# Fifteen small second loads of the weights beside a running stream

## What was changed

SyncE issues 15 more transfers. Transfer k (1 to 15) copies k rows, of 128 + 8k columns of 4 bytes, from `w_pairs` to the place in `w32` where the same values already are. They go out in groups of at most four after the landing signals of rounds 1 and 2, and a wait for all of them stands at the end of SyncE's program.

```diff
+        again = sem("weights_landed_again")
...
                 for slot in range(2):
                     sp.wait_ge(landed[RING - 2 + slot], 16 * i + 16)
                     sp.sem_inc(begin[slot], 1)
+
+                    if i == 0 and slot == 1:
+                        sp.wait_ge(product_mm, len(GROUPS))
+                    if i >= 1:
+                        at = 2 * (i - 1) + slot
+                        for k in range(4 * at + 1, min(4 * at + 5, 16)):
+                            lo = 256 * (k - 1)
+                            sp.dma_start(w_flat[0:k, lo:lo + 128 + 8 * k], w_pairs[0:k, lo:lo + 128 + 8 * k]).then_inc(again, 16)
...
             for i in range(2):
                 sp.wait_ge(out_done[i], 16)
+            sp.wait_ge(again, 16 * 15)
```

## The program it belongs to

```python
rate_emb = emb_rate[rate_idx]                                   # 2048 x 64
genre_emb    = (genre_idx    @ W_genre.T)    / genre_idx.sum(1)     # 25 columns
director_emb = (director_idx @ W_director.T) / director_idx.sum(1)  # 2186 columns
actors_emb   = (actors_idx   @ W_actor.T)    / actors_idx.sum(1)    # 8030 columns
feats = concatenate((rate_emb, genre_emb, director_emb, actors_emb), axis=1)
y = feats @ W_lin.T + b_lin                                     # 2048 x 64, f32
```

## Where the time went without the edit

| What | Value |
|---|---|
| median time | 212.16 us (212.09 to 212.37) |
| profiled execution: its own time | 212.36 us |
| its span in the profile | 210.6 us |
| TensorE matmul busy | 157.0 us (75%) |
| VectorE busy | 139.4 us (66%) |
| stream queue's packets, share of 16 transfer engines | 95.1% |

### Its profile

How to read it: one execution, slowest core, us unless ns; L and a number is a source line. 1 busy time by engine, 2 the same in 40 slices (tenths; PEclk the granted TensorE clock), 3 DMA queues, 4 the chain that set the end, 5 groups by cost and what they waited for, 6 DMA issues and landing times.

```text
span 210.6 us, 3540 instructions
## 1 busy us (share of the span) xinstructions
PE 157.0 (75%) x1484; PEld 139.2 (66%) x1484; DVE 139.4 (66%) x198; ACT 20.4 (10%) x38; POOL 20.6 (10%) x43
## 2 busy tenths in 40 slices
PE   0799985999996686777585669865585977685974
PEld 0489975999995575666485558755475866575852
DVE  1612899999998737585573748567373856747994
ACT  2152783000000000000000000000000000000043
POOL 7200000121111111100111110101124000000000
PEclk9996697899999889999789996999889699799998
DMA  7999999999999999999999999999999999999991
GB/s 192 301 324 215 216 216 218 217 212 216 215 216 217 218 214 216 216 214 218 216 216 218 218 214 216 216 212 216 218 216 218 217 216 214 216 212 211 210 246 23
DMA packets 6087, 45.43 MB, mean 216 GB/s; under 512 B 832, under 2 KB 1216, under 8 KB 2112
## 3 DMA queue, kind: packets, MB, share of 16 engines
q0 software_dynamic: 5360, 41.95, 95.1%
q1 hardware_dynamic: 720, 3.39, 4.2%
HBM read 86.76 MB, written 0.52 MB: 414 GB/s over the span
## 4 chain that ended last, share of the span: by engine, by line
DMA 63%; PE 4%; DVE 2%; POOL 1%; issue 1%; ACT 0%; ACTq 0%; SPq 0%; DVEq 0%; POOLq 0%
DMA ring<-x_stream 63%; PE acts L475 3%; DVE seen L389 1%; POOL ring L244 1%; ACT junk L281 0%; DVE sums_dg L354 0%; DVE seen L432 0%; DVE out_sb L366 0%; DVE sums_act L354 0%; PE products L552 0%; DVE inv_dg L353 0%; DVE wide L435 0%; ACTq L66 0%; DVE out_sb L380 0%; SPq L186 0%
## 5 line engine op out<-in xcount | busy, mean ns | idle before, releaser
L389 DVE TENSOR_TENSOR seen<-seen,ring 128x2560 uint32<-128x2560 uint32 x30 | 84.7, 2824 | 47.8 <-DMA ring<-x_stream 47.3
L475 PE MATMUL acts<-w_parts,ring 128*128 128x193 bf16 x1008 | 98.1, 257 | 19.2 <-DMA ring<-x_stream 16.1
L475 PEld LDWEIGHTS acts<-w_parts,ring 128*128 128x128 bf16 x1008 | 91.0, 102 | 24.0 <-DMA ring<-x_stream 18.7
L475 PE MATMUL dirgen<-w_parts,ring 128*128 128x193 bf16 (+1 forms) x304 | 36.1, 268 | 25.4 <-DMA ring<-x_stream 17.3
L475 PEld LDWEIGHTS dirgen<-w_parts,ring 128*128 128x128 bf16 (+1 forms) x304 | 27.9, 104 | 33.1 <-DMA ring<-x_stream 18.8
L221 POOL DMA_DIRECT2D ring<-x_stream x30 | 16.0, 545 | 132.1 <-PE acts L475 83.4
L281 ACT ACTIVATE junk<-ring,minus_one 128x1536 bf16<-128x1536 uint16 (+1 forms) x2 | 2.3, 1148 | 168.4 <-DMA ring<-x_stream 168.4
L354 DVE TENSOR_REDUCE sums_dg<-dirgen 128x128 f32<-128x384 f32 x16 | 8.6, 538 | 0.0
L332 DVE TENSOR_TENSOR w_parts<-w_rest,w_parts 128x512 bf16<-128x512 f32 (+1 forms) x11 | 7.0, 646 | 0.1
L264 ACT CAST w_parts<-w_rest 128x512 bf16<-128x512 f32 (+1 forms) x11 | 6.5, 592 | 2.1 <-DVE w_rest L341 2.1
L341 DVE TENSOR_TENSOR w_rest<-products,w_parts 128x512 f32<-128x512 f32 x4 | 2.7, 690 | 5.6 <-ACT w_parts L268 5.4
(11 more groups left out here) (57 smaller groups left out, 68.0 us busy)
## 6 DMA issues: line engine op xcount, KB each, us to landing
ring<-x_stream POOLq DMA_DIRECT2D x30, 1280.0 KB, 42.9
w<-w_pairs SPq DMA_DIRECT2D x1, 2048.0 KB, 14.6
ring<-x_stream POOLq DMA_DIRECT2D x2, 640.0 KB, 41.1
ring<-x_stream POOLq DMA_DIRECT2D x2, 384.0 KB, 41.1
w<-w_pairs SPq DMA_DIRECT2D x1, 576.0 KB, 3.9
out<-out_sb SPq DMA_DIRECT2D x1, 480.0 KB, 5.9
ring<-x_stream POOLq DMA_DIRECT2D x1, 256.0 KB, 43.2
ring<-x_stream POOLq DMA_DIRECT2D x2, 128.0 KB, 44.0
```

The source lines that it names most:

```text
L389: nc.vector.tensor_tensor(seen[:, :], seen[:, :], ring[:, n % RING, :].bitcast(U32), ALU.bitwise_or).then_inc(checked, 1)
L475: return nc.tensor.matmul(region[:, t, 0:MOVING], entries, w_parts[rows, slot, 0:MOVING], start=start, stop=False, skip_group_check=True)
```

## Forecast, written ahead of the run

The prediction took the transfer engines to bound the kernel from about 105 us on. Nothing removed, 1.1 us added for rows and marks on the most loaded engine, SyncE's issuing free: 212.16 us before became 213.2 us, range 212.2 to 215.0.

## Timing with the edit

Run time stayed within half a per cent, up by 0.23%.

The changed kernel took 212.59 us (212.44 to 213.11) beside 212.10 us before: +0.49 us, a ratio of 1.0023 with a 95% interval of 1.0016 to 1.0031, which is +0.34 to +0.66 us. Both medians are of 13 runs; the 212.16 us ahead of the prediction is that of the first three of the 13 before.

What follows compares the result with a forecast made beforehand.

Steps and rivals of the forecast that it cites:

- the transfer engines bound the kernel: From about 105 us on: transfer engines' busy share 1.02 to 1.03 at 214 to 216 GB/s in both middle stretches.
- the time goes up: Whole kernel: slower by over 0.2% at chance 0.70, within 0.2% at 0.26, faster at 0.04; forecast 213.2 us.
- SyncE's issuing costs nothing: SyncE's small issues, 0.39 to 0.43 us each, do not count: TensorE's signal goes out ahead of each group.
- landings are over 5 us apart: Stream landings in SyncE's loop: over 5 us between them, against groups of at most four issues of 0.39 to 0.43 us.
- each of the 15 transfers writes an end mark on all 16 engines, 240 in all: Small transfers: an end mark on each of 16 engines for each of 15 transfers, 240 short packets, 22 ns each.
- a row costs 31 + 22 ns and its mark 22 more, about 75 ns: Engine with a row of each transfer: 15 x (31 + 22) ns for rows, 15 x 22 ns for marks, 1.1 us.
- the engine with most rows ends last: End of the stream: the engine with most rows ends last, paying 1.1 us; an even spread gives about 0.7 us.
- the queue of eight loads gives no lag back: Stream queue: about eight waiting loads let the engine with most rows lag without giving the lag back; no separate size.
- bytes alone would give 0.47 us: All 120 added rows and the marks: by bytes alone, 101 KB at 216 GB/s, 0.47 us of the whole set.

## Looking back

### Why the prediction was right in kind and twice too large

Main cause of the measured +0.49 us (+0.34 to +0.66): the transfer engines are full where the change acts (busy share 1.03 from 105 to 203 us), so the stream's end moves by what the added packets cost the engines that are last anyway. A lag, as in the table above, is how much later than the leading engine's an engine's 4-byte packet for a slab starts. In the packet records of the changed kernel the three largest lags at slab 15 were 1,440, 1,440 and 1,444 ns. By the steps of the lags, one of the engines at 1,440 got nine rows with their marks and stood last at slab 26, with 1,860 ns beside 1,817 of the next: the largest lag grew by 0.42 us. The engine with most rows, fifteen, paid 0.66 us by the same steps, from 58 to 713 ns, but it had been 1.4 us ahead of the last one.

- **That the transfer engines bound the kernel and that the time goes up: right.** Their busy share was 1.02 to 1.03 in the middle stretches before, and 1.03 in both after. The chain of waits still consists of stream transfers of 42.84 to 45.00 us.
- **That SyncE's issuing costs nothing: right.** The issues took a median of 0.297 us, the first started at 102.11 us, after TensorE's release at 102.10 us, and none stands in the chain that ended last. That landings are over 5 us apart does not stand in the rows that the forecast named for it; the trace has slots 6 and 7 landing at about 102.1 and 108.1 us.
- **That each of the 15 transfers writes an end mark on all 16 engines, 240 in all: wrong.** The page after has 120 more packets under 512 B. A transfer of k rows left k marks as far as the totals tell: 120 in the changed kernel, 42, 240 and 90 in the experiments, as many as rows each time. For the engine with a row of every transfer this changes nothing, if each row's mark is on the row's engine: it has 15 marks either way, so it is not what made the forecast too large. SyncE's wait for 16 x 15 was met all the same. In the semaphore records of the trace `again` has 135 updates: 120, as many as marks, and 15 more, one for each transfer, 0.07 to 0.17 us after its issue ended (the first four at 102.53 to 103.48 us, ahead of any mark). With sixteen rows a transfer it has 240, as many as marks. The records give no sizes of these updates and no engine numbers; that the same engines are used each time rests on the steps of the lags.
- **That a row costs 31 + 22 ns and its mark 22 more, about 75 ns: too large, the mis-sized term of the sum.** The average over the 720 packets of the plain queue was the source; it does not hold beside the stream. Its 27 GB/s follows from the profile before: 216 GB/s over 16 engines is 13.5 GB/s written by each, and the slabs land as 2-byte values from integers of 4 bytes, so twice as much is read (the page has 86.76 MB read from HBM and 45.43 MB in packets). That the plain queue reads as fast was the author's estimate; its packets of 16,384 bytes took a median of 624 ns, 26 GB/s, which is close. For its small packets 22 ns was high: those of 256 bytes (in the last store, from 209 us on) took a median of 18 ns in all, of which the bytes are 9 at 27 GB/s. A 544-byte row followed singly in the packet records set its engine back by about 40 ns, its mark included, and 38 of these had passed when the next stream packet began, before the mark; the mark's record lasts 22 ns, but it held the engine up for some 2 ns. With sixteen rows in every transfer all 16 lags grew alike (by 318 to 323 ns over the first eight transfers), as 15 rows and 15 marks on each engine would have it; the last fell back by 665 ns, so 44 ns for a row with its mark, and the kernel took 212.74 us, +0.61 us. For fifteen rows the forecast had 1.1 us. (Its 31 ns is the mean of all 120 rows; the rows of an engine that gets one of each transfer average 768 bytes, 28 ns by the same sum, which takes off under 0.05 us.)
- **That the engine with most rows ends last: wrong.** The sum took the 16 engines as level at the start. They were not: just before the first small transfer their lags reached from 1 to 1,444 ns. With the transfers cut to at most three rows, so that only the three most loaded engines had anything to do, the kernel took 212.10 us beside 212.13 us, no change. With ninety transfers of one row, all on one engine, it took 214.40 us, +2.27: past its lead, that engine does set the end, 2.31 us after the next by the packet records. This step and the one before weigh alike: 44 ns in place of 75 turn 1.1 us into 0.66, and nine rows in place of fifteen turn this into about 0.4.
- **That the queue of eight loads gives no lag back: right.** With the ninety single rows the lag of the loaded engine only grew, and it stood at 3,678 ns as the stream ended.
- **That bytes alone would give 0.47 us: the same figure by chance.** Sixteen rows a transfer move 184 KB, which at 216 GB/s would be 0.85 us, against 0.61 measured (0.40 to 0.91, so this alone does not decide). Ninety single rows move 60 KB, 0.28 us, against 2.27. In these runs it is not the bytes that set the time but the engine that the packets land on.

What is not settled: which engine was last in the timed executions. The lags are seen in profiled executions only, and there the last engine's lag at slab 15 ran from 1,363 to 1,703 ns over five of them, so the 0.42 us is that of one execution, beside an interval of 0.34 to 0.66 us. The two profiled executions, before and after, differ by only 0.1 us in their spans.

### What to carry to other kernels

Where the transfer engines are full, price extra transfers by engine and not by bytes: here, by the steps of the lags, SyncE's transfers of few rows fell on the same engines every time; that cost nothing as long as these had a lead (212.10 us beside 212.13), and 41 to 47 ns a row with its mark on the engine that ended last (41 with ninety single rows, 44 with sixteen a transfer, 47 in the changed kernel). Spread over all 16 engines, 240 rows cost 0.61 us; on one engine, 90 rows cost 2.27 us. Before taking the mean over 16 engines from a profile, look at how far apart the engines end a transfer: here it was 1.4 to 1.7 us.

### What the hardware showed beyond that

The engines keep their distance from slab to slab, and then jump: in the changed kernel the 16 lags of slab 10 recur within 1 ns at slab 15. Part of the jumps stand beside instruction loading. The page of the changed kernel has these on a queue of their own:

```profile
q8 instruction: 4, 0.07, 0.1%
```

These are four packets of 16 KB, of 893 to 974 ns each in the packet records. One of them starts between the marks of slabs 7 and 8, and there one engine's lag goes from 148 to 1,238 ns, by 1.09 us, while the others stay. Another starts between the marks of the first two slabs, and there an engine goes from 307 to 1,441 ns and is the last from then on, until the small transfers come. So a queue with a share of 0.1% of 16 engines stands beside 1.13 us on the one engine that ends last. In all five traces an instruction packet of 8 KB starts at 133.6 to 134.1 us, and between the marks around it, of slabs 20 and 21, one engine falls back by 0.53 us. That these packets cause the lag fits their time and size; no run took them away.

A stream packet of 10,240 bytes takes an engine about 756 ns from one start to the next, and a small row slips in singly: the 544-byte row of the first transfer took 41 ns in the records, the next stream packet began 38 ns after the row did, and the row's mark came only after that stream packet (the packets are put to one engine by their times). Rows that wait on one engine go through slowly: with ninety single rows, the first thirty ran from 63.1 to 103.0 us, most of them 1.56 us apart, two stream packets and the row with its mark.
